# Self-attention on eight cores: another order of VectorE's work within a pair of heads, and one output product moved to the last pair

### What is the reference?

```python
# x: 256 tokens x 256 channels for each core, 16 heads of 64 channels
h = layer_norm(x, g, b)
q, k, v = heads(h @ wq), heads(h @ wk), heads(h @ wv)
attn = softmax(einsum('bihd,bjhd->bhij', q, k) * 64 ** -0.5)
out = einsum('bhij,bjhd->bihd', attn, v).reshape(B, S, 1024)
x = out @ wo + bo + x
```

### What was edited?

VectorE did the low part of pair p last in the pair; now it does it in the next pair, after the normalisation of that pair's second head. The low part of the last pair stays behind the loop. On TensorE the output product of pair 5 (`PAIRS - 3`) moves from pair 6 to pair 7, between the two turns. The arithmetic is the same.

```diff
             if p + 1 < PAIRS:
                 scores(p + 1)
             turn(2 * p)
+            if p == PAIRS - 1:
+
+                o_project(pe, s, g, r, PAIRS - 3)
             turn(2 * p + 1)
             if p + 2 < PAIRS:
                 qk(p + 2)
             elif p + 2 == PAIRS and g + 1 != EARLY_CONTEXT:
 
                 cross_keys(pe, g + 1, 0)
-            if p >= 1:
+            if p >= 1 and p != PAIRS - 2:
                 o_project(pe, s, g, r, p - 1)
             weigh(p)
         o_project(pe, s, g, r, PAIRS - 1)
...
         v_copy(3)
         for p in range(PAIRS):
             normalise(2 * p + 1)
+            if p > 0:
+                dve_o_low(dve, s, r, p - 1)
             if p + 1 < PAIRS:
                 maxima(2 * p + 2)
                 maxima(2 * p + 3)
             pT_copy(2 * p + 1)
             if p + 1 < PAIRS:
                 normalise(2 * p + 2)
-            dve_o_low(dve, s, r, p)
+        dve_o_low(dve, s, r, PAIRS - 1)
         dve_residual(dve, g, s["o_step"], PAIRS * (r + 1))
```

### What did one profiled run look like?

One profiled execution on the slowest core, in us unless ns is written; L12 is line 12 of the kernel. 1 busy time (PEld: TensorE's weight loads), 2 busy tenths in 40 slices (PEclk: granted clock), 3 DMA queues, 4 the chain that ended last, 5 costly groups with the idle time before them and its releaser, 6 DMA issues.

```text
span 416.9 us, 7317 instructions; the slowest of 8 cores (412.9 to 416.9 us)
## 1 busy us (share of the span) xinstructions
PE 367.0 (88%) x2560; PEld 298.9 (72%) x2560; DVE 223.7 (54%) x522; ACT 198.3 (48%) x685; POOL 168.5 (40%) x132
## 2 busy tenths in 40 slices
PE   1949998489989999999899999999899997689596
PEld 0837776368879987777578689878676775577396
DVE  3643775346645436776456644234546666366543
ACT  2525665056534435666266444451446663366332
POOL 2136588912454925808212636905124063100100
PEclk9997999869999999999999999999899999699999
DMA  7999699986279898916383287895034020000000
GB/s 222 276 255 264 179 355 302 327 256 187 67 206 280 287 235 203 319 72 200 94 279 124 102 235 201 283 286 186 0 117 136 2 104 0 13 2 0 3 0 27
DMA packets 21207, 69.66 MB, mean 167 GB/s; under 512 B 2866, under 2 KB 4786, under 8 KB 21170
## 3 DMA queue, kind: packets, MB, share of 16 engines
q1 hardware_dynamic: 12322, 41.32, 36.3%
q0 software_dynamic: 7344, 26.74, 19.4%
q10 hardware_dynamic: 1504, 1.13, 1.2%
HBM read 42.18 MB, written 0.26 MB: 102 GB/s over the span
## 4 chain that ended last, share of the span: by engine, by line
PE 63%; DMA 11%; issue 7%; DVE 7%; ACT 6%; POOL 5%; DVEq 0%; SPq 0%; POOLq 0%; ACTq 0%
PE O_ps L323 7%; DMA stage<-w_in 6%; DMA W<-stage 5%; PE A L272 4%; POOL W L1249 4%; PE A L279 4%; PE A L273 4%; PE Q L272 3%; PE Q L279 3%; PE S L494 3%; PE Q L273 3%; PE T L402 3%; DVE prob L1056 2%; PE T L553 2%; ACT S L869 2%
## 5 line engine op out<-in xcount | busy, mean ns | idle before, releaser
L1249 POOL TENSOR_TENSOR W<-stage,W 128x1024 fp32r<-128x1024 f32 x51 | 120.5, 2370 | 34.2 <-DMA W<-stage 33.6
L1238 POOL DMA_DIRECT2D W<-stage x51 | 28.8, 566 | 125.8 <-PE A L279 48.9
L272 PE MATMUL Q<-hTh,W 128*128 128x256 f32 x132 | 40.4, 332 | 12.6 <-POOL W L1249 5.9
L951 DVE TENSOR_TENSOR oTl<-O_ps,oTh 128x256 fp32r<-128x256 f32 x48 | 20.3, 423 | 57.1 <-ACT oTh L707 57.1
L272 PEld LDWEIGHTS Q<-hTh,W 128*128 128x128 f32 x132 | 27.2, 206 | 16.7 <-POOL W L1249 6.1
L869 ACT ACTIVATE S<-S,negmax 128x77 f32<-128x77 f32 x104 | 31.1, 301 | 16.5 <-DVE negmax L1100 13.6
L402 PE MATMUL T<-ident,prob 128*128 128x128 f32 x192 | 31.1, 286 | 5.8 <-DVE prob L1056 4.5
L273 PE MATMUL Q<-hTh,W 128*128 128x256 f32 x132 | 36.0, 299 | 0.0
L707 ACT ACTIVATE oTh<-O_ps 128x256 fp32r<-128x256 f32 x48 | 18.5, 386 | 34.1 <-PE O_ps L323 34.1
L779 ACT ACTIVATE S<-S,negmax 128x256 f32<-128x256 f32 x66 | 29.7, 452 | 9.0 <-DVE negmax L1040 8.7
L402 PEld LDWEIGHTS T<-ident,prob 128*128 128x128 f32 x192 | 20.1, 141 | 19.3 <-DVE prob L1056 11.5
(11 more groups left out here) (201 smaller groups left out, 953.6 us busy)
## 6 DMA issues: line engine op xcount, KB each, us to landing
stage<-w_in SPq DMA_DIRECT2D x54, 512.0 KB, 5.3
W<-stage POOLq DMA_DIRECT2D x51, 512.0 KB, 6.4
W<-w_in SPq DMA_DIRECT2D x20, 384.0 KB, 10.3
W<-w_in SPq DMA_DIRECT2D x8, 512.0 KB, 6.8
bias<-bias_in ACTq DMA_DIRECT2D x7, 128.0 KB, 9.1
bias<-bias_in SPq DMA_DIRECT2D x2, 128.0 KB, 11.7
mln<-mln_in SPq DMA_DIRECT2D x2, 128.0 KB, 11.2
out<-X SPq DMA_DIRECT2D x2, 128.0 KB, 2.0
```

Of the source, the lines that this page charges most:

```text
L272: nc.tensor.matmul(o, lhs[0], rhs[0], start=(n in starts), stop=False, skip_group_check=True)
L1238: pool.dma_start(high(i), staged(i)).then_inc(high_loaded[n % NSTAGE], 16)
L1249: nc.gpsimd.tensor_tensor(low(i), staged(i), high(i).bitcast(F32), ALU.subtract).then_inc(pool_split, 1)
```

### How fast was the old version?

| | us |
|---|---|
| median of 3 runs | 425.04 (421.67 to 427.78) |
| the profiled execution's own time | 418.71 |
| its span on the slowest core (all cores 412.9 to 416.9) | 416.9 |
| busy in that span: TensorE matmuls | 367.0 (88%) |
| TensorE weight loads | 298.9 (72%) |
| VectorE | 223.7 (54%) |
| ScalarE | 198.3 (48%) |
| GpSimd | 168.5 (40%) |

### Did it help?

Change in run time: -1.6%.

The changed kernel takes 415.75 us (median of 4 runs, 415.0 to 417.12) beside 423.89 us for the kernel before in the same comparison. The ratio is 0.9838, 95% interval 0.9801 to 0.9874: 1.6% or 6.9 us less, between 5.3 and 8.4 us. It is taken over the fast runs alone (in a slow one, which any kernel can have, the cores of a die show a lower clock and the time is longer), so it isn't the quotient of the two medians, which lie 8.1 us apart.

What follows compares the result with a forecast made beforehand. The prediction had TensorE working back to back in the self-attentions except where each pair's second turn waits for its normalisation. Gains of 0.5, 3.8 and 3.0 us, together about 7 of 425.04 us, gave 418.0 us, range 413.0 to 423.0.

Steps and rivals of the forecast that it cites:

- terms for the three self-attentions: Gains by self-attention: first 0.5 us, second all of about 3.8 us, third 3.0 us, together about 7 us.
- the two large terms: Second self-attention: all of about 3.8 us gained; third: 3.0 us, as no cross-attention keys fill its pair 6.
- 0.33 us out of the 1.15 us: Middle pair, first turn to next product: about 0.33 of 1.15 us is the second turn's wait for its normalisation.
- a third of the weight loads' 11.5 us of waiting: TensorE's 24 waits for normalisations sum to 11.5 us; a third, about 3.8 us, in each self-attention.
- 0.5 us there: First self-attention: almost nothing gained, 0.5 us, as its end hangs on GpSimd, for whose reciprocal VectorE idles 5.69 us.
- the 1.73 us that VectorE sat in front of the low part: Middle pair: VectorE waits 1.73 us for ScalarE's high part, only then normalises the second head; claimed cause of the wait.
- fill what is left: Last pair: the earlier normalisation removes the longest wait, 1.4 us for the weight load; the moved product fills the remainder.
- only changes places: Third self-attention: no cross-attention keys fill pair 6, so the moved product only changes places; 3.0 us counted there.
- the case that it held them and the weighing back: Low part delays maxima, copy back and weighing: 0.42 us in each of 21 pairs, 8.8 us added; slower given 0.02.

### Why was the prediction right?

The forecast was 418.0 us, 7 us less than before, with 413 to 423 as its range; measured were 415.75 us, by the ratio 6.9 us less than the kernel before. The forecast's terms for the three self-attentions, 0.5, 3.8 and 3.0 us, add up to 7.3, which it rounds to 7. Measured were 0.5 (no more than the spread between executions), 3.5 and 2.85 us, so the two large terms came as forecast. That the total agrees to 0.1 us is luck: its interval is 5.3 to 8.4 us, and the profiled execution of the change lost 2.5 us in two feed-forward stages to a lower clock, which the forecast didn't count.

**The main cause.** Before the change VectorE did the low part of pair p-1 between the two normalisations of pair p, and TensorE, which bounds the loop, stood in front of the second turn. Put behind the second normalisation, the low part takes nobody's time: from turn to turn a middle pair falls from 5.53 to 5.22 us, pair 1 from 5.97 to 5.36, and the last two pairs up to the last product from 9.65 to 7.93 us. These are differences of starts on the slowest core of each execution, with pairs counted from 0: the first turns of pairs 1, 2, 3 and 6 and the start of the last product, before and then with the change.

```profile
166.97 0.66 PE L402 MATMUL T<-ident,prob 128*128 128x128 f32 x4
172.94 1.40 PE L402 MATMUL T<-ident,prob 128*128 128x128 f32 x8
178.47 1.40 PE L402 MATMUL T<-ident,prob 128*128 128x128 f32 x8
195.07 1.40 PE L402 MATMUL T<-ident,prob 128*128 128x128 f32 x8
204.72 0.39 PE L272 MATMUL A<-W,oTh 128*128 128x256 f32 x1 [0.47 <-ACT oTh L707]
...
168.34 1.23 PE L402 MATMUL T<-ident,prob 128*128 128x128 f32 x8
173.70 1.09 PE L402 MATMUL T<-ident,prob 128*128 128x128 f32 x8
178.93 1.09 PE L402 MATMUL T<-ident,prob 128*128 128x128 f32 x8
194.59 1.09 PE L402 MATMUL T<-ident,prob 128*128 128x128 f32 x8
202.52 0.39 PE L272 MATMUL A<-W,oTh 128*128 128x256 f32 x1 [0.47 <-ACT oTh L710]
```

Four middle pairs, pair 1 and the last two make 4 x 0.31 + 0.61 + 1.72 = 3.57 us, and the second self-attention fell from 59.2 to 55.6 us on every core. With this order alone, the product left where it was, the kernel took 413.53 us (ratio 0.9811) and the second self-attention 55.64 us. So the order is the cause, and all of it.

**The size of the wait.** The forecast read 0.33 us out of the 1.15 us between the first turn and the next product, and took a third of the weight loads' 11.5 us of waiting for each self-attention, not of the 4.5 us that TensorE's matmul rows show for the same wait: in a middle pair those rows show no idle time at all, only eight turns in one row of 1.40 us. Measured: 1.15 became 0.85 us. Of 3.8 us forecast for the second self-attention 3.5 came, of 3.0 for the third 2.85, between cores with the same clock there.

**The first self-attention.** The forecast counted 0.5 us there, because its end hangs on GpSimd, which computes the reciprocal only behind its share of the weights. That held: with the change GpSimd splits weights on core 3 until 81.8 us and goes on to the reciprocal at once. TensorE's part ends earlier: the residual starts at 66.3 us instead of 70.4 (means of the 8 cores). But the normalised input starts at 81.4 instead of 81.9: of 4.0 us only 0.5 are kept, and VectorE's time from the residual to the normalised input grew from 11.5 to 15.0 us. The 0.5 itself is no more than the spread: in the three profiled executions with VectorE's old order the normalised input starts at 80.9 to 82.1 us, in the four with the new one at 80.9 to 81.6. TensorE idles there, and around that wait its granted clock stands at 0.50 (1.2 GHz): for 13 to 15 us with the old order, and for 16.6 and 17.5 us in the two executions of the change, means of the cores. A gain upstream of another engine's queue becomes a longer wait.

**What the forecast had wrong within the mechanism.** It explained the late normalisation by the 1.73 us that VectorE sat in front of the low part until ScalarE had written the high part. With that wait put back in front of the normalisation, and only the low part left behind it, VectorE idled 1.42 us again and the middle pair took 5.23 us, as with the whole change: the normalisation was done at 177.11, half way between the first turn, 176.76, and the next product, 177.60, which is where the second turn needs it. The wait fits into the slack of the second turn; the 0.34 us of the low part behind it did not. The wait costs only in pair 1 and the last pair: 0.7 us in the second self-attention.

The Trainium skill's page "PSUM — Partial Sum Buffer", section "Engine vs sequencer instructions", says that the queues of ScalarE, VectorE and GpSimd are strictly first in, first out. The trace agrees: before, VectorE had the exponentials at 177.35 and began the reciprocal behind the low part, at 178.28.

**The moved product.** The forecast had it "fill what is left" of the last pair's wait. In the second self-attention nothing is left: with the new order alone the eight turns of the last pair run together. Alone, with the old order, it hides 0.75 us behind the wait in the second self-attention and nothing in the third, and the time is the same within its interval (ratio 0.9970, 0.9928 to 1.0013). Two remedies for one wait don't add up. In the third self-attention it costs 0.25 us beside the new order, which the forecast's "only changes places" missed. Without the product in pair 6, TensorE runs out of work there and the weighing waits for ScalarE's copy:

```profile
342.36 1.09 PE L402 MATMUL T<-ident,prob 128*128 128x128 f32 x8
343.79 1.70 PE L323 MATMUL O_ps<-probT,V 128*64 128x256 f32 x8 [0.34 <-ACT probT L710]
```

From the first turn of pair 6 to that of pair 7 it takes 3.18 us with the product in pair 6 or without it, and in the last pair the product sets the second group of turns back, from 0.91 to 1.21 us behind the first.

**The way that it could have gone wrong.** The low part now stands ahead of the maxima, and the forecast gave 433.8 us for the case that it held them and the weighing back. In a middle pair before, the maxima start at 173.54, 1.67 us after the start of the scores; in the changed kernel they come 1.18 us after it (171.17, scores from 169.99, on core 1). They come earlier although 0.41 us of low part now stand in front of them, so neither they nor the copy were held.

### What carries over to other kernels?

In an engine's fixed order, place each piece of work by when its consumer asks: set the end of the work against the time at which the consumer would start without it, and move the piece with slack behind the piece without. An engine's idle time is no measure of what it costs: 1.42 us of waiting were free here, and the 0.34 us of work behind them were not, because the wait had used up the slack. Before counting a gain in a repeated stage, look for what ends each copy of it; where another engine's queue does, the gain turns into a longer wait.

### What was not expected of the hardware?

In the profiled execution of the change the two feed-forward stages were 1.5 and 1.0 us longer, though nothing in them is changed. Busy times and granted clock of core 3 in the first of them (columns: stretch, length, TensorE, weight loads, VectorE, ScalarE, GpSimd, granted clock, DMA share, GB/s):

```profile
132.00:135.00 3.00, 3.00 (x28) 3.00 (x27) 1.10 (x4) 1.25 (x3) 1.01 (x3) 1.00 0.94 230
135.00:138.00 3.00, 3.00 (x26) 3.00 (x26) 1.25 (x3) 1.33 (x3) 3.00 (x2) 0.91 0.76 274
138.00:141.00 3.00, 3.00 (x25) 3.00 (x25) 1.39 (x3) 0.86 (x2) 2.98 (x3) 0.81 0.96 318
141.00:144.00 3.00, 3.00 (x25) 3.00 (x24) 0.44 (x2) 0.96 (x3) 3.00 (x3) 0.81 0.60 195
```

The granted clock fell from 1.00, the full 2.4 GHz, to 0.81, which is neither that nor the half of it, while TensorE was busy throughout, and 25 matmuls ran in 3 us instead of 28. In the five profiled executions of other kernels (before, before again, either part alone, the wait put back) and in the repetition of the change the same stage took 25.8 or 25.9 us on every core. The Trainium skill's page "TensorE: Matmul & The Clock Gate", in Part 1, describes a third clock level at 13/16, set by a current limit for a whole die; 0.81 agrees with that figure. All eight cores show the 0.81 in this stage, for 15.2 us on each core of the first die and for 7.5 to 8.7 us on the second. It isn't the changed kernel's alone: the profiled execution of the kernel before has it too, from 400 us to the end on cores 4 and 5. What set it off here and not in the other executions no run shows.
